# Both expert stages of a two-layer decoder: first projections with the weights as the stationary operand

## Chip, cores and metric

The kernel runs on one core of one Trainium2 chip. The metric is the device time of one execution in microseconds, as the median of several runs. A profiled execution has a time of its own and a trace, whose span goes from the first to the last instruction.

## What is computed

A decoder of two layers in f32, on x of 8 sequences x 512 rows x 256 columns: in each layer a self-attention, a cross-attention over 64 context rows and a mixture of experts, each added to x. The parts that the change touches, cut from the reference:

```python
# layer 0, experts: 8 experts, 2 of them for each row
logits = jnp.einsum('bsh,he->bse', x, router_w) + router_b
topk_p, topk_i = jax.lax.top_k(jax.nn.softmax(logits, axis=-1), 2)
for e in range(8):
    h = jax.nn.relu(jnp.einsum('bsh,hf->bsf', x, w1[e]) + b1[e])      # 256 -> 512
    y = jnp.einsum('bsf,fh->bsh', h, w2[e]) + b2[e]                   # 512 -> 256
    out = out + w[..., None] * y
# layer 1, experts: one shared expert for every row, and 2 of 8 for each row
scores = jax.nn.softmax(xt @ gate_w.T, axis=-1)
_ffn = lambda x, wg, wu, wd: jax.nn.silu(x @ wg) * (x @ wu) @ wd      # 256 -> 688 -> 256
y = sum_of_two_weighted(_ffn(xt, wg[e], wu[e], wd[e])) + _ffn(xt, sg, su, sd)
```

Every part takes the layer norm of x.

## The kernel before

x stays in SBUF as 32 tiles of 128 rows. The program is a row of stages with a barrier between them; in each stage every engine has its own list of instructions, and semaphores join them. TensorE is called PE here, VectorE DVE, ScalarE ACT, GpSimdE POOL, and SP issues most of the DMAs. "Turning" a tile is a transposition on PE into PSUM.

**First expert stage** (`l0_experts`). The rows lie sorted by expert in 71 tiles in DRAM (`slots_x`). A software pipeline runs over the tiles, four to a loop pass (`over_tiles`); one word of `g.experts` per pass tells the experts. In step i, PE projects tile i (`h_ps`, L1560: x as the loaded operand, 2 matmuls of 512 columns of w1), turns the h of tile i-1 (L1566: 4 turns), turns the x of tile i+1 (L1543) and projects the h of tile i-2 (L1575: 4 matmuls of 256 columns of w2). DVE adds b1 to h (L1613), copies x (L1598) and adds b2 to y (L1620). ACT takes relu of the turned h (L1586). SP fetches x four tiles ahead and stores y. Ahead of the pipeline SP also loads what the next attention needs (`late.sync`).

**Cross attention of layer 1** (`l1_cross_attention`). A loop over the 8 sequences. PE's list holds, for each, the attended sum, the norm's turns (L167), four output pieces (L2647 to L2655) and between these the similarity of the next sequence (L2606) and its softmax pieces.

**Router of layer 1** (`logits`). A stage of its own: norm of x, turns, and 8 matmuls of 8 columns for each sequence (L1320); meanwhile SP loads the shared expert's weights.

**Second expert stage** (`l1_ffn`). 16 shared tiles ("own"), 71 sorted tiles, 16 shared tiles, in one pipeline (`over_shared_and_sorted`); the shared tiles are written out, the sorted ones loop. In step i PE does the gate and up projections of tile i (`up_ps`, L1866: x loaded, 8 matmuls of 344 columns, in two halves), turns the h of tile i-1 (L1873: 6 turns), turns the x of tile i+1 (L1837) and does the down projection of tile i-2 (L1882: 6 matmuls of 256 columns). ACT takes silu of the gate (L1899) and copies the turned h (L1903, L1904); DVE multiplies (L1972), copies x (L1912) and takes y (L1980, L1984). Under the first shared tiles DVE picks the experts and places (`choose`), makes the normed rows (`make_sorted`, L1915, a ring of four) and POOL scatters them (L1813, two scatters for each of 32 tiles); SP loads the weights of six experts at once and of the last two when five tiles are scattered. The first sorted tile is fetched when all are scattered. Two DVE lines set the order there:

```python
after(dve, placed[t % UNROLL], 32 * (t // UNROLL))
normed(rows[:, t % UNROLL, :], t).then_inc(rows_ready, 1)
```

So DVE waits, within its own list, until the scatters of four tiles before are through.

## Time and profile before

| | |
|---|---|
| median of 3 runs | 2588.05 us (2587.41 to 2594.76) |
| the profiled execution | 2585.04 us, its span 2583.3 us |
| PE busy | 2272.6 us, 88% of the span |
| weight loads (PEld) | 1592.0 us |
| DVE busy | 1166.0 us, 45% |
| ACT busy | 705.9 us, 27% |
| POOL busy | 637.6 us, 25% |
| mean granted clock of PE | 0.93 |

The busy shares are means over stages with different bounds, so a stage has to be looked at by itself. PE's matmuls overlap: the printed duration of one is longer than the distance to the next. An f32 matmul of the program shows as two records in the trace, a turn as one. Idle times stand in brackets behind an instruction, with what ended them; where the engine named had long been done, it was something else.

### The profile page before, as it was taken

To read this page: it belongs to the slowest core of one execution; us is meant where nothing else is said; L and a number is where in the kernel's file an instruction comes from. 1 tells how busy PE (TensorE), PEld (TensorE's weight loads), DVE (VectorE), ACT (ScalarE), POOL (GpSimd) and SP (SyncE) were. 2 spreads that over 40 slices of the span, in tenths; PEclk is the share of its full clock that TensorE was granted. 3 is DMA by queue.
4 is the path that set the end of the run, shared out by engine and by line. 5 is a ranking of instruction groups with operands and counts; after the bars stand their busy time and mean duration, and the time that the engine had idled before them with its cause. 6 is when DMAs were issued, how large, how long until landed. Compare 5 with 4: busy or idle time off the path is not lost. (4 is left out here: it accounts for less than half of the span.)

```text
span 2583.3 us, 35711 instructions
## 1 busy us (share of the span) xinstructions
PE 2272.6 (88%) x10946; PEld 1592.0 (62%) x10947; DVE 1166.0 (45%) x3360; ACT 705.9 (27%) x1372; POOL 637.6 (25%) x804
## 2 busy tenths in 40 slices
PE   7996888639999578888888789898999999999998
PEld 4763555427777344555555467775677777777766
DVE  4553888633333356667666245543222222222244
ACT  2222554301111224444444322111122222222211
POOL 1112767654000223333322200105400000000053
PEclk9997999859999869999989789878999999999999
DMA  9910000222222233333333000153201111111033
GB/s 322 386 63 1 1 7 27 88 86 67 65 63 65 71 80 69 80 82 79 83 75 67 19 3 5 35 197 137 68 31 32 32 32 32 32 32 32 23 102 95
DMA packets 146745, 185.23 MB, mean 72 GB/s; under 512 B 21122, under 2 KB 114882, under 8 KB 146370
## 3 DMA queue, kind: packets, MB, share of 16 engines
q1 hardware_dynamic: 132722, 148.60, 19.9%
q0 software_dynamic: 12288, 33.57, 4.2%
q10 hardware_dynamic: 1616, 1.57, 0.2%
q8 instruction: 63, 1.03, 0.2%
q14 instruction: 56, 0.46, 0.1%
HBM read 75.42 MB, written 74.19 MB: 58 GB/s over the span
## 5 line engine op out<-in xcount | busy, mean ns | idle before, releaser
L1866 PE MATMUL e_up_ps<-e_wgu,e_xT 128*128 x1136 | 340.1, 452 | 0.0
L1972 DVE TENSOR_TENSOR e_h<-e_act_g,e_up_ps 128x344 f32<-128x344 f32 x206 | 105.6, 513 | 494.4 <-PE e_ht_ps L1873 399.1
L2405 DVE CUSTOM_DVE_ANT_0 a_s_ps<-a_s_ps,a_causal 128x512 f32<-128x512 f32 (+3 forms) x512 | 241.1, 516 | 115.9 <-PE a_s_ps L2190 107.1
L1899 ACT ACTIVATE e_act_g<-e_up_ps 128x344 f32<-128x344 f32 x206 | 94.2, 457 | 692.7 <-DVE e_h L1972 387.1
L1866 PEld LDWEIGHTS e_up_ps<-e_wgu,e_xT 128*128 128x128 f32 x1136 | 215.8, 190 | 102.2
L2329 ACT ACTIVATE a_prob<-a_st_ps 128x512 f32<-128x512 f32 (+1 forms) x384 | 197.8, 523 | 292.9 <-PE a_st_ps L2207 287.3
L1821 POOL DMA_INDIRECT e_wgu<-slots_y,slot x64 | 60.8, 949 | 654.8 <-DMA slots_y<-e_y 599.9
L2190 PE MATMUL a_s_ps<-a_ks,rf_qs 68*128 68x512 f32 (+3 forms) x512 | 155.6, 372 | 60.1 <-DVE a_most L2405 47.1
L2207 PE MATMUL a_st_ps<-rf_qs,a_ks 128*128 128x512 f32 (+3 forms) x512 | 186.5, 415 | 12.2 <-DMA rf_qs<-a_m_lo 8.9
L1882 PE MATMUL e_y_ps<-e_wd,e_hT 128*128 x852 | 195.7, 379 | 0.0
L2117 POOL TENSOR_SCALAR_AFFINE_SELECT a_prob<-a_prob 128x256 f32<-128x256 f32 x256 | 101.7, 422 | 364.2 <-ACT a_prob L2329 362.9
L1866 PE MATMUL e_up_ps<-e_own_gu,e_xT 128*128 128x344 f32 x512 | 165.8, 480 | 22.5 <-DVE e_xT L1912 17.8
L1882 PEld LDWEIGHTS e_y_ps<-e_wd,e_hT 128*128 128x128 f32 x852 | 156.3, 190 | 18.3
L2207 PEld LDWEIGHTS a_st_ps<-rf_qs,a_ks 128*128 128x128 f32 x512 | 96.0, 202 | 104.1 <-issue 44.8
L2190 PEld LDWEIGHTS a_s_ps<-a_ks,rf_qs 68*128 68x128 f32 x512 | 100.0, 207 | 94.5 <-DVE a_most L2405 71.3
L1866 PEld LDWEIGHTS e_up_ps<-e_own_gu,e_xT 128*128 128x128 f32 x512 | 102.9, 202 | 76.4 <-DVE e_xT L1912 19.4
L1560 PE MATMUL e_h_ps<-e_w,e_xT 128*128 x284 | 135.4, 599 | 2.9 <-DVE e_xT L1598 2.9
L1575 PE MATMUL e_y_ps<-e_w,e_hT 128*128 x568 | 134.2, 379 | 0.0
L1586 ACT ACTIVATE e_hT<-e_ht_ps 128x512 f32<-128x512 f32 x71 | 42.4, 597 | 292.2 <-PE e_ht_ps L1566 292.2
L1575 PEld LDWEIGHTS e_y_ps<-e_w,e_hT 128*128 128x128 f32 x568 | 102.5, 190 | 11.0
L2221 PE MATMUL a_o_ps<-a_prob,a_v 128*32 128x512 f32 (+3 forms) x1024 | 103.0, 479 | 1.4 <-POOL a_prob L2117 1.4
L1613 DVE TENSOR_TENSOR e_h<-e_h_ps,e_spare 128x512 f32<-128x512 f32 x71 | 49.1, 692 | 94.6 <-PE e_h_ps L1560 94.6
(417 smaller groups left out, 3831.3 us busy)
## 6 DMA issues: line engine op xcount, KB each, us to landing
slots_x<-zero_row SPq DMA_DIRECT2D x4, 8448.0 KB, 50.5
e_xin<-slots_x SPq DMA_DIRECT2D x142, 128.0 KB, 2.0
slots_y<-e_y SPq DMA_DIRECT2D x142, 128.0 KB, 1.7
e_w<-in_L_ffn_w SPq DMA_DIRECT2D x16, 512.0 KB, 9.5
rf_qs<-a_hi SPq DMA_DIRECT2D x32, 256.0 KB, 5.1
a_ks<-a_hi SPq DMA_DIRECT2D x32, 256.0 KB, 5.2
rf_qs<-a_lo SPq DMA_DIRECT2D x32, 256.0 KB, 6.5
a_ks<-a_lo SPq DMA_DIRECT2D x32, 256.0 KB, 7.3
```

Source lines behind the costliest of these rows:

```text
L1560: last = pe.matmul(h_ps[:, j, :], xT[:, j, k * P:(k + 1) * P], w1[:, e, k, :], start=k == 0, stop=k == KT - 1)
L1575: last = pe.matmul(y_ps[:, j, 0:D], hT[:, j, c * P:(c + 1) * P], w2[:, e, c, :], start=c == 0, stop=c == C - 1)
L1866: last = pe.matmul(up_ps[:, 2 * half_ + u_, 0:H], xT[:, j, k * P:(k + 1) * P], up[:, k, u_, half_ * H:(half_ + 1) * H], start=k == 0, stop ...
L1882: last = pe.matmul(y_ps[:, 0:D], hT[:, j, c * P:(c + 1) * P], down[:, c, :], start=c == 0, stop=c == C - 1)
L1899: act.activation(act_g[:, :], up_ps[:, 2 * half_, 0:H], ACT.Silu).then_inc(gated, 1)
L1972: dve.tensor_tensor(h[:, half_ * H:(half_ + 1) * H], act_g[:, :], up_ps[:, 2 * half_ + 1, 0:H], ALU.mult).then_inc(h_kept, 1)
L2117: below = lambda two: pool.affine_select(out=two, in_=two, compare_op=ALU.is_ge, fill=0.0, base=0, pattern=[[0, 2], [1, P]], channel_multi ...
L2190: last = pe.matmul(s_ps[:, u % 2, off:off + (t + 1) * P], qs[0:ROW_M, head, t * P:(t + 1) * P], ks[0:ROW_M, head, 0:(t + 1) * P], start=Tr ...
L2207: last = pe.matmul(st_ps[:, u % 2, off:off + S - t * P], ks[:, head, t * P:(t + 1) * P], qs[:, head, t * P:], start=True, stop=True)
L2221: last = pe.matmul(o_ps[r:r + 2 * HD, t * P:], v[:, t, gr * GH + h, :], prob[:, gr % 2, h, K_AT[t]:K_AT[t] + S - t * P], start=t == 0, sto ...
L2329: act.activation(prob[:, gr % 2, u // 3, (u % 3) * BANK:(u % 3) * BANK + cols], st_ps[:, u % 2, 0:cols], ACT.Exp).then_inc(exp_done, 1)
L2405: last = dve.tensor_tensor_reduce(s_ps[:, u % 2, off:off + cols], s_ps[:, u % 2, off:off + cols], causal[:, S - cols:], 1.0, -3.0e38, ALU. ...
```

## The change

In both expert stages the first projection is written the other way round: the weights are the loaded (stationary) operand, 128 columns at a time, and the turned x moves, 128 columns. The result comes out with the hidden dimension on the partitions, so h is not turned any more. A loaded operand is taken from a fixed address: ACT copies the weights of a sorted tile's expert there, in the first stage into two buffers (`w1_of`), in the second piece by piece into a ring of three slots, six units a tile. The gate's and up's last 48 columns share one unit. The biases of the first stage lie on the partitions now.

Moreover the router of layer 1 moves into the cross attention, whose loop is written out for the 8 sequences; a sequence is routed two to three sequences later. The shared expert's weights are loaded there, behind the first context rows. `w_sim` and `b_sim` are loaded in the first expert stage. The context projection stands behind the first similarity. The loads of the last two experts are held back piece by piece behind the scatters.

```diff
# l0_experts
+            sp.dma_start(g.w_sim[:, :, :], io["L1_xattn_w_sim"].rearrange("(f k p) -> p f k", f=3, p=P),
+                         allow_slow_non_contiguous=True).then_inc(g.sim_loaded, 16)
...
-                    for k in range(KT):
-                        last = pe.matmul(h_ps[:, j, :], xT[:, j, k * P:(k + 1) * P], w1[:, e, k, :], start=k == 0, stop=k == KT - 1)
+                    pe.wait_ge(w1_here, i + 1)
+                    for c in range(C):
+                        for k in range(KT):
+                            last = pe.matmul(h_ps[:, j, c * P:(c + 1) * P], w1_of[:, j, k, c * P:(c + 1) * P], xT[:, j, k * P:(k + 1) * P],
+                                             start=k == 0, stop=k == KT - 1)
...
-                    for c in range(C):
-                        last = pe.transpose(ht_ps[:, 1 - j, c * P:(c + 1) * P], h[:, 1 - j, c * P:(c + 1) * P], g.ident[:, :])
...
+                    after(act, h_done, i - 1)
+                    act.activation(w1_of[:, j, :, :], w1[:, experts[place + 2], :, :], ACT.Copy).then_inc(w1_here, 1)
# l1_ffn
+    UPS, FULL, SLOTS = F + PAD + LAST, (C - 1) * P, 3
+    OWN_UNITS = ((0, P), (2 * P, 3 * P), (UPS, UPS + P), (UPS + 2 * P, UPS + 3 * P), (4 * P, 5 * P), (UPS + 4 * P,))
...
+                behind = lambda n: None if rows is None else rows + 2 * n
+                after_rows(behind(0))
                 sp.dma_start(wgu[:, e, :, 0, :], io["L1_ffn_wg"][e].rearrange("(k p) f -> p k f", p=P)).then_inc(done, 16)
+                after_rows(behind(1))
...
-                                last = pe.matmul(up_ps[:, 2 * half_ + u_, 0:H], xT[:, j, k * P:(k + 1) * P],
-                                                 up[:, k, u_, half_ * H:(half_ + 1) * H], start=k == 0, stop=k == KT - 1)
+                    for unit, own_at in enumerate(OWN_UNITS):
+                        if not is_own(i, looped):
+                            pe.wait_ge(copied, (i - FRONT) * COPIES + copies_until(unit))
+                        bank, first = UNIT_BANK[unit]
+                        for n, at in enumerate(own_at):
                             for k in range(KT):
+                                weights = own_gu[:, k, at:at + P] if is_own(i, looped) else slot_of(unit)[:, k, n * P:(n + 1) * P]
+                                last = pe.matmul(up_ps[:, j, bank, (first + n) * P:(first + n + 1) * P], weights, xT[:, j, k * P:(k + 1) * P],
+                                                 start=k == 0, stop=k == KT - 1)
+                        last.then_inc(up_done, 1)
...
+            def copy_weights(i, e, looped, units):
+                for unit in units:
...
+                    act.wait_ge(up_done, i * UNITS + unit + 1 - SLOTS)
+                    for to, half_, at, n in UNIT_COPIES[unit]:
+                        act.activation(slot_of(unit)[:, :, to:to + n], wgu[:, e, :, half_, at:at + n], ACT.Copy).then_inc(copied, 1)
...
+                if sorted_tile:
+                    copy_weights(i, experts[place + 2], looped, range(SLOTS))
                 if looped or 1 <= i <= N:
+                    gate(i - 1, 1 - j)
+                if sorted_tile:
+                    copy_weights(i, experts[place + 2], looped, range(SLOTS, UNITS))
# l1_cross_attention
+                turn_routed(b - 3, 1)
                 if ahead:
                     norm.tensor(b + 1, free=[(ac_kept, b + 1)], buf=1 - j)
                 output(b, j, 0)
                 if ahead:
                     similarity(b + 1, 1 - j)
+                logit(b - 3)
...
+                turn_routed(b - 2, 0)
```

Three places in the order of the program show what moves. The first is PE's list in the loop of sorted tiles (the end of a tile and the start of its down projection; an x with a number stands for so many matmuls of the program in a row; `ht` is the turned h, `ring` and `rows` are the slots with the copied weights). Before:

```order
L1866 ISA
L1866 MATMUL e_up_ps<-e_wgu,e_xT 128x344
L1873 MATMUL e_ht_ps<-ident,e_h 128x128 x6
L1832 ISA
L1837 MATMUL e_xt_ps<-ident,e_xin 128x128 x2
L1882 ISA
L1882 MATMUL e_y_ps<-e_wd,e_hT 128x256
```

And the same piece of the changed program:

```order
L1774 MATMUL e_up_ps<-e_xT,e_ring 128x128 x4
L1769 REGISTER_ALU
L1774 MATMUL e_up_ps<-e_xT,e_rows 128x128 x2
L1737 ISA
L1742 MATMUL e_xt_ps<-ident,e_xin 128x128 x2
L1784 ISA
L1784 MATMUL e_y_ps<-e_wd,e_hT 128x256
```

The six turns of h are gone from between the up part and the turns of x, and the up part is made of groups of four matmuls (the last one of two) of 128 columns.

The second is ACT's list in the same loop, one tile (`act_g` is the gate's silu). Before:

```order
L1897 ISA
L34 REGISTER_ALU
L1899 ACTIVATE e_act_g<-e_up_ps 128x344
L1897 REGISTER_ALU
L34 REGISTER_ALU
L1899 ACTIVATE e_act_g<-e_up_ps 128x344
L1903 ACTIVATE e_hT<-e_ht_ps 128x512
L1904 ACTIVATE e_hT<-e_ht_ps 128x256
```

Now, from the second copy of a tile on:

```order
L1804 ACTIVATE e_ring<-e_wgu 128x512
L1804 ISA
L1804 ACTIVATE e_rows<-e_wgu 128x512
L1809 ACTIVATE e_hT<-e_up_ps 128x512
L1810 REGISTER_ALU
L1811 ACTIVATE e_hT<-e_up_ps 128x128
L1812 ACTIVATE e_hT<-e_up_ps 48x128
L1802 REGISTER_ALU
L1804 ISA
L1804 ACTIVATE e_ring<-e_wgu 128x512
L1802 REGISTER_ALU
L1804 ISA
```

The gate of the tile before stands between the third and the fourth unit's copies.

The third is PE's list where the cross attention ends. Before, behind the last output piece:

```order
L2655 MATMUL c_out_ps<-c_w,c_prodT 128x256 x2
L2508 UNCONDITIONAL_BRANCH
L1302 UNCONDITIONAL_BRANCH
L1308 MATMUL r_logit<-ident,r_gate_rows 128x8 x2
L167 MATMUL r_turn<-ident,r_xn 128x128 x16
L1320 MATMUL r_logit<-r_gate,r_xnT 128x8 x8
```

And now:

```order
L2639 MATMUL c_out_ps<-c_w,c_prodT 128x256 x2
L2653 MATMUL c_routed_ps<-ident,r_xn 128x128 x4
L2662 MATMUL c_routed_ps<-c_gate,r_xnT 128x8 x8
L2653 MATMUL c_routed_ps<-ident,r_xn 128x128 x8
L2662 MATMUL c_routed_ps<-c_gate,r_xnT 128x8 x8
L2653 MATMUL c_routed_ps<-ident,r_xn 128x128 x8
L2662 MATMUL c_routed_ps<-c_gate,r_xnT 128x8 x8
L2475 UNCONDITIONAL_BRANCH
L1729 UNCONDITIONAL_BRANCH
L1742 MATMUL e_xt_ps<-ident,e_xin 128x128 x2
```

The stage of its own is gone; logits of three sequences are left behind the last output piece, and the first turn of the second expert stage follows.

## Rows read from the trace of the kernel before

**Rows 1.** Busy time by stage: stretch, us, PE, PEld, DVE, ACT, POOL busy, clock, DMA

```profile
545.00:870.00 325.00, 295.11 (x1282) 206.35 (x1282) 114.23 (x256) 43.39 (x73) 46.47 (x48) 0.96 0.20 64
...
1652.00:1703.00 51.00, 41.08 (x194) 40.46 (x194) 30.91 (x131) 8.94 (x11) 13.48 (x31) 0.53 0.12 42
1703.00:1850.00 147.00, 127.98 (x513) 92.58 (x514) 57.49 (x157) 25.47 (x59) 60.14 (x64) 0.91 0.49 170
1850.00:2400.00 550.00, 549.86 (x2447) 417.42 (x2446) 121.07 (x271) 113.66 (x272) 2.06 (x3) 1.00 0.10 33
```

**Rows 2.** PE in order of time, sorted loop: start us, us, instruction, tile, xcount

```profile
1907.78 4.79 PE L1866 MATMUL e_up_ps<-e_wgu,e_xT 128*128 x16
1912.41 0.82 PE L1873 MATMUL e_ht_ps<-ident,e_h 128*128 128x128 f32 x6
...
1913.28 2.76 PE L1882 MATMUL e_y_ps<-e_wd,e_hT 128*128 x12
1915.88 4.79 PE L1866 MATMUL e_up_ps<-e_wgu,e_xT 128*128 x16
```

**Rows 3.** PE in order of time, one tile of the first expert stage

```profile
591.14 1.88 PE L1560 MATMUL e_h_ps<-e_w,e_xT 128*128 x4
592.86 0.60 PE L1566 MATMUL e_ht_ps<-ident,e_h 128*128 128x128 f32 x4
...
593.51 1.89 PE L1575 MATMUL e_y_ps<-e_w,e_hT 128*128 x8
595.24 1.88 PE L1560 MATMUL e_h_ps<-e_w,e_xT 128*128 x4
```

**Rows 4.** PE in order of time, cross attention of layer 1, from period to period

```profile
1570.24 1.09 PE L167 MATMUL c_turn<-ident,c_xn 128*128 128x128 f32 x8 [1.31 <-ACT c_acT L2719]
...
1573.33 1.89 PE L2606 MATMUL c_sim_ps<-c_key,c_xnT 128*128 x16
1575.06 0.65 PE L2647 MATMUL c_out_ps<-c_cw,c_attT 128*128 x2
...
1588.23 1.09 PE L167 MATMUL c_turn<-ident,c_xn 128*128 128x128 f32 x8 [1.30 <-ACT c_acT L2719]
```

**Rows 5.** PE in order of time, from the last output to the first shared tile

```profile
1649.70 1.03 PE L2655 MATMUL c_out_ps<-c_w,c_prodT 128*128 128x256 f32 x4
...
1663.25 3.42 PE L1320 MATMUL r_logit<-r_gate,r_xnT 128*128 128x8 f32 x16
...
1697.20 3.55 PE L1320 MATMUL r_logit<-r_gate,r_xnT 128*128 128x8 f32 x16 [0.38 <-DVE e_L L1355]
...
1705.38 7.19 PE L1866 MATMUL e_up_ps<-e_own_gu,e_xT 128*128 128x344 f32 x16 [0.61 <-DVE e_xT L1912]
```

**Rows 6.** Order of time at the start of the cross attention: SP's issue, DVE's wait

```profile
1478.25 0.41 SPq L2549 DMA_DIRECT2D c_w_sim<-in_L_xattn_w_sim  x1
...
1484.92 0.29 DVE L2731 TENSOR_SCALAR c_w_wide<-ones,c_w_sim 128x128 f32<-128x128 f32 x1 [7.68 <-DMA c_w<-in_L_xattn_W_qv]
```

**Rows 7.** ACT's groups: xcount | busy us, mean ns of one | idle before

```profile
L1903 ACT ACTIVATE e_hT<-e_ht_ps 128x512 f32<-128x512 f32 x103 | 60.9, 592 | 1.3 <-PE e_ht_ps L1873 1.3
...
L1904 ACT ACTIVATE e_hT<-e_ht_ps 128x256 f32<-128x256 f32 x103 | 40.2, 390 | 0.0
L1016 ACT ACTIVATE e_spare<-e_spare 128x1024 f32<-128x1024 f32 x32 | 33.6, 1051 | 4.6 <-POOL e_spare L843 4.6
```

**Rows 8.** Order of time among the shared tiles: DVE, POOL, PE

```profile
1784.08 0.51 DVE L1972 TENSOR_TENSOR e_h<-e_act_g,e_up_ps 128x344 f32<-128x344 f32 x1 [8.26 <-DMA c_gate_bias<-in_L_ffn_router_b]
...
1752.68 1.11 POOL L1813 DMA_INDIRECT slots_x<-e_wd,slot  x1 [49.28 <-DVE slot L1237]
...
1850.44 0.96 POOL L1813 DMA_INDIRECT slots_x<-e_rows,slot  x1 [0.30 <-issue]
1851.71 0.96 POOL L1813 DMA_INDIRECT slots_x<-e_rows,slot  x1 [0.30 <-issue]
...
1856.36 0.44 PE L1837 MATMUL e_xt_ps<-ident,e_xin 128*128 128x128 f32 x2
```

More of the change, by code:

```diff
@@ L209, in setup @@
     g.tile_rows = sb("tile_rows", [1, SLOT_TILES], I32)
+    g.w_sim, g.b_sim = sb("w_sim", [P, 3, KT]), sb("b_sim", [P, 1])
+    g.sim_loaded = ctx.enter_context(nc.semaphore("sim_loaded"))
     g.slots_x = nc.dram_tensor("slots_x", [(E * EXPERT_TILES + E) * P, D], F32, kind="Internal").ap()
@@ L1486, in gpsimd, with l0_experts @@
         pool.wait_ge(consts, ROW_CONSTS)
-def l0_experts(nc, g, w1, w2, b1, b2, loaded, biases, late):
+def l0_experts(nc, io, g, w1, w2, b1, b2, loaded, biases, late):
     F = 2 * D
@@ L1752, in own_no, with slot_of @@
             return i if i < FRONT else i - SLOT_TILES
+        def slot_of(unit):
+            return ring[:, unit % SLOTS] if unit % SLOTS < SLOTS - 1 else rows[:, 0:KT, :]
         def x_at(i, j):
@@ L1773, in _ @@
                 sp.wait_ge(placed[t % UNROLL], 32 * (t // UNROLL + 1))
-            for e in range(E - LATE, E):
-                load(e, late_loaded)
+            for n, e in enumerate(range(E - LATE, E)):
+                load(e, late_loaded, EARLY + 2 * PIECES * n)
             def fetch(i, j):
@@ L1891, in _ @@
             act.activation(r.EX[:, :, :], r.L[:, :, :], ACT.Exp).then_inc(r.exp_done, 1)
+            experts = []
+            def copy_weights(i, e, looped, units):
+                for unit in units:
+                    if not looped and i == FRONT and unit == SLOTS - 1:
+                        for n in range(UNROLL):
+                            act.wait_ge(placed[n], 32 * NT // UNROLL)
+                    act.wait_ge(up_done, i * UNITS + unit + 1 - SLOTS)
+                    for to, half_, at, n in UNIT_COPIES[unit]:
+                        act.activation(slot_of(unit)[:, :, to:to + n], wgu[:, e, :, half_, at:at + n], ACT.Copy).then_inc(copied, 1)
@@ L1894, in steps @@
                 j = place % 2
-                if looped or i < N:
-                    for half_ in range(2):
-                        act.wait_ge(up_done, 4 * i + 2 * half_ + 1)
-                        after(act, h_kept, 2 * i + half_)
-                        act.activation(act_g[:, :], up_ps[:, 2 * half_, 0:H], ACT.Silu).then_inc(gated, 1)
+                sorted_tile = looped or FRONT <= i < BACK
+                if place == 0 and sorted_tile:
+                    if not looped and i == FRONT:
+                        act.wait_ge(r.placed, 2)
+                        act.wait_ge(loaded, 16 * 4 * (E - LATE))
+                        act.wait_ge(late_loaded, 16 * 4 * LATE)
+                    experts[:] = load_experts(act, g, u - FRONT_GROUPS)
@@ L2663, in _ @@
             turn_attention(0)
+            project_context()
             weighted_mean(0, 0)
@@ L2666, in _ @@
             pe.wait_ge(b_loaded, 16)
-            def body(b, j):
-                ahead = within(b + 1)
+            for b in range(B):
+                j, ahead = b % 2, within(b + 1)
                 attended(b)
+                turn_routed(b - 3, 1)
                 if ahead:
@@ L2711, in _ @@
             norm.scalar(0)
+            act.wait_ge(gate_turned, 1)
+            act.activation(gate[:, :, :], routed_ps[:, 0:KT * E].rearrange("p (k e) -> p k e", k=KT), ACT.Copy).then_inc(gate_kept, 1)
+            act.wait_ge(ready, 4)
             exponentials(0)
@@ L2714, in _ @@
             keep_attT(0)
-            def body(b, j):
+            for i in range(2):
+                keep_context(i)
+            for b in range(B):
+                j = b % 2
                 act.wait_ge(ac_done, b + 1)
@@ L2770, in _ @@
             shifts(0)
-            def body(b, j):
+            for b in range(B):
+                j = b % 2
                 dve.wait_ge(hbar_done, b + 1)
@@ L2797, in body @@
                     dve.tensor_tensor(xt, out_ps[:, i, :].rearrange("p (t d) -> p t d", t=2), xt, ALU.add).then_inc(x_done, 1)
-            over_pairs(dve, body)
+            routed_stats(B - 1)
+            for r in range(B - 3, B):
+                keep_logits(r)
+            dve.wait_ge(l_kept, B)
 def build(nc, io, out):
```

390 lines of the change are left out of this document (200 added, 190 removed).

## The prediction

> **What bounds the kernel now.** I read the busy time by stage first, to see which engine sets each stage that the diff touches; then TensorE (PE) in order of time, one period of each loop; then the idle time ahead of single instructions at the stage borders. In both expert stages PE is the bound: 295.11 of 325 us between 545 and 870, where VectorE (DVE) is busy 114.23 and ScalarE (ACT) 43.39, and 549.86 of 550 us in the sorted loop of the last stage, with the clock at 1.00 [rows 1]. A cycle that PE saves there shortens the stage, as long as the other engines keep up. Two stretches are different: the router stage of 51 us runs at a granted clock of 0.53, and the 16 shared tiles ahead of the sorted loop have PE busy only 127.98 of 147 us at 0.91 [rows 1].
>
> The printed mean of one PE instruction is a latency and overlaps the next one, so I take cadences: the time from one burst's first start to the next burst's first start. One f32 matmul is two passes (two records). In the sorted loop a tile takes 8.10 us: 16 passes of 344 columns in 4.63 us (0.289 each), 8 turns (six of h, two of x, one record each, 128 columns on 128 loaded columns) in 0.87 (0.109 each), 12 passes of 256 columns in 2.60 (0.217 each) [rows 2]. In the first expert stage a tile takes 4.10 us: 4 passes of 512 columns in 1.72 (0.430 each), 6 turns in 0.65, 8 passes of 256 in 1.73 [rows 3].
>
> **The price of a new pass.** The change makes the weights stationary, so a pass moves 128 columns and each one loads 128 new columns. The trace has no such f32 pass. Columns alone: from 256 to 512 columns a pass grows by 0.213 us, so 128 columns are 0.106. The load alone: 16 passes of 64 columns on a 128x128 load take 1.73 us, 0.108 each, though their columns would take half of that [rows 4]. So the lower end is 0.108, where load and columns hide each other, and the upper end 0.215, where they run in series. The nearest row is the turn, with both sizes 128: 0.109 [rows 2, 3]. I take 0.109. There are 44 such passes for each of 103 tiles and 16 for each of 71, 5,668 in all, so each ns of error is 5.7 us.
>
> **Sorted loop and last shared tiles.** A tile's new PE time is 44 x 0.109 = 4.80, two turns of x 0.22 and the unchanged 2.60: 7.62 us, against 8.10. The six turns of h (0.65) go and the up part grows by 0.17. 71 x 0.48 = -34 us; the 16 shared tiles behind them -8.
>
> ACT now copies the weights: seven copies of 2,752 elements a tile. With 0.592 for 512 elements, 0.390 for 256 and 1.051 for 1,024 from SBUF [rows 7], they come to 4 x 0.59 + 0.47 + 0.26 + 0.39 = 3.5 us (352 and 96 elements by the slope between the rows); with three activations (0.59, and 0.29 twice for 128 by the same slope) 4.7 of 7.62. A unit of eight passes takes PE 0.87 us and a copy 0.6, and the copy for unit u+3 waits for unit u, so two units (1.74) cover it. The place to look is the gate of the tile before, queued between copies 2 and 3: it ends about 2.1 us after the up part; unit 3 of the next tile starts 2.82 + 2.6 us after it. Nothing stalls. If that cover went, each tenth of a us would cost 7 us. DVE's three multiplications stand behind y's copy and are wanted only a whole tile later.
>
> **First expert stage.** 16 x 0.109 + 0.22 + 1.73 = 3.69 against 4.10: 71 x 0.41 = -29 us. ACT needs 1.05 + 0.59 of 3.69. DVE's x copy, in line behind the bias addition, now has y's 1.73 and the two turns as cover, 0.44 less than before; with DVE busy a third of the stage [rows 1] I cost it at 0. SP issues w_sim and b_sim ahead of the fifth tile's fetch, 0.41 us for the first [rows 6]: 0 to +2, taken +1. The bias loads have the whole stage before as cover.
>
> **Router folded into cross attention.** From the last output burst (1649.70 plus 1.03) to the first shared tile at 1705.38 are 54.7 us [rows 5]. The last 4.6, from the end of the last logits at 1700.75, remain. Of the rest stays a tail: the last sequence's statistics, rows, turns and logits cannot begin before its x is final. The old stage needed 15.9 us from 1650.73 to the end of its first logits at 1666.67 [rows 5]; the same chain with a smaller norm and two older sequences in line: 12 to 18, taken 14. Gone: 36 us. Inside the loop five sequences gain 8 turns (0.87) and 16 logit passes at the 0.108 of the short pass (1.74), one gains 0.44: 13.5. A period is 17.99 us with 1.31 idle ahead of the norm's turns [rows 4], and one half of the turns stands just there: 5 x 0.44 = 2.2 is hidden. Net +11. At the start DVE waits 7.68 us for transfers that are now older [rows 6]; but the context projection moves behind the first similarity, so of that I take 4 (0 to 7.7). Sum -29.
>
> **Shared tiles ahead of the loop.** From 1705.38 to the turn of the first sorted tile at 1856.36 are 151.0 us [rows 5, 8]; 15 periods and one up part with h's turns make 126.8, so 24 are stalls and slow clock. One stall is DVE's, 8.26 us ahead of a multiplication whose inputs are ready (the DMA named there had long been done), soon after the two late experts' loads went out [rows 8], and PE waits with it; pacing those loads behind the rows may free it or not. The work itself gives 15 x 0.48 = -7. A floor holds it back: POOL's 64 scatters take 1.27 us each when they run on, 81 us, and ran from 1752.68 to 1852.64 [rows 8], so at most 19 us can go before the fetch of the first sorted tile is late instead. I take -10, from -19 to +10 (another stall like the one above).
>
> **Sum.** -34 - 8 - 29 + 1 - 29 - 10 - 1 (h's turns off the very end) = -110. The profiled execution took 2585.04 us (span 2583.3); that is 3 below the median of the three runs shown, 2588.05. 2585 - 110 = **2475 us**. About 0.3% (8 us) is what a measurement of this kernel can tell from no change.
>
> **The rivals.**
> *Loads that are only partly hidden (slower).* With 128 columns on 128 loaded ones neither is longer than the other, so any jitter shows, and unlike a turn these are true f32 weights. Against it: the turns have just these sizes and keep 0.109 [rows 2]; true f32 weights keep 0.108 under 64 columns [rows 4]. It decides from 110 / 5.67 = 19 ns, a pass of 0.128; halfway to the series price, 0.162, it gives 5,668 x 0.053 = +300: 2775 us. The Trainium skill, in "TensorE: Matmul & The Clock Gate", section "Back-to-back issue gap", speaks for it: in a stream of load and matmul pairs both set the spacing, and at 128 columns it gives about 81 ns where the isolated formula gives 56. As an estimate that ratio on 0.109 makes 0.159 a pass. The rows on turns do not show it. Chance 0.06.
>
> *ACT or a semaphore paces the sorted loop.* For it: ten activations a tile where four stood, registers to compute for each, a ring of three. Against: 4.7 of 7.62 us. If the loop stays at 8.10, the 42 us of the last stage are lost: 2517. Chance 0.10.
>
> *The stalls of the shared tiles stay or grow.* The waits of DVE for scatters are still in line ahead of its next x copy. The front gives +10 for -10: 2495. Chance 0.15.
>
> *The router costs inside what it saved outside.* Its six ACT instructions and DVE's statistics of each sequence sit ahead of work that PE waits for; if each of six sequences loses 3 us: 2493. Chance 0.13.
>
> *The change does not do what it says:* unit waits at each sorted tile eat the gain of both expert stages, -39 stays from router and front alone and a few us of new waits with it: about 2550. Chance 0.03.
>
> **How the numbers follow.** Forecast 0.53: 2475. The range takes the front's better end and the lower pass price (-9 - 6, and -4 from the start and tail) down to 2455, and reaches up over the router and front cases to the paced loop: 2455 to 2515. Faster by over 0.3% holds in all cases but the first rival and a corner of the last: 0.92; within 0.3%: 0.02; slower: 0.06.
>
> **What would show it.** Right: a sorted period of 7.6 us with 44 up passes in 4.8; a first-expert period of 3.7; cross attention with the logits inside and 18 us or so from its last output to the first shared tile; ACT near 60% busy in the loop. Wrong: an up part of 5.3 us or more with PE never idle (loads not hidden); PE idle ahead of up passes and released by ACT's copies; idle gaps of several us among the shared tiles; a cross attention period well over 20.6 us.

## The result and the profile after

The changed kernel takes 2521.57 us (median of 10 runs, 2511.38 to 2536.31); the kernel before took 2590.63 beside it (2579.78 to 2608.35). The ratio is 0.9735, 95% interval [0.9704, 0.9766]: 69 us less, where 110 were forecast. The median lies 6.6 us above the end of my range. The profiled execution took 2518.28 us (span 2516.5, mean clock 0.933), 66.8 less than the profiled execution before.

Cut at the same events in both traces (each the start of a first or last burst on PE), the two executions differ like this:

| stretch | before, us | after, us | change | forecast |
|---|---|---|---|---|
| first expert stage, first turn to first matmul of self-attention | 300.3 | 274.1 | -26.2 | -28 |
| self-attention of layer 1 (unchanged code) | 607.6 | 599.6 | -8.0 | 0 |
| cross attention and router, to the first shared tile's up part | 228.9 | 211.5 | -17.4 | -29 |
| shared tiles ahead of the loop, to the first sorted up part | 153.8 | 163.7 | +9.9 | -10 |
| sorted loop, first to last up pass | 570.8 | 545.3 | -25.5 | -34 |
| shared tiles behind it, to the last up pass | 136.0 | 137.2 | +1.2 | -8 |
| the rest (start and end) | 585.9 | 585.1 | -0.8 | -1 |

Self-attention is no work of the change: in the 16 kernels below, which all have the same code there, it took 599.7 to 619.5 us. That alone makes one execution of this program differ from the next by some 20 us.

The busy time by stretch of the changed kernel, with the columns of [rows 1]:

```profile
545.00:840.00 295.00, 268.10 (x1846) 252.16 (x1846) 113.86 (x254) 114.04 (x142) 46.09 (x47) 0.95 0.22 71
...
1628.00:1653.00 25.00, 16.38 (x82) 13.86 (x80) 6.32 (x22) 9.20 (x16) 3.73 (x7) 0.64 0.02 4
1653.00:1817.00 164.00, 135.51 (x907) 126.85 (x908) 60.48 (x170) 15.68 (x48) 64.67 (x64) 0.89 0.46 157
1817.00:2362.00 545.00, 545.00 (x4101) 523.29 (x4100) 143.98 (x356) 310.30 (x707) 0.00 (x0) 1.00 0.11 33
2362.00:2500.00 138.00, 131.18 (x937) 122.63 (x936) 58.87 (x142) 14.60 (x48) 58.29 (x62) 0.95 0.29 82
```

In the sorted loop PE is never idle and ACT, with its copies, is busy 310 of 545 us (57%): ACT does not pace it. The trouble stands in the third line: among the shared tiles ahead of the loop PE is idle for 28 of 164 us, although its work there is shorter than before.

PE in order of time in the sorted loop (start, length of the burst, instruction, tile, number of passes), to be read beside [rows 2]:

```profile
2342.30 1.95 PE L1774 MATMUL e_up_ps<-e_xT,e_ring 128*128 128x128 f32 x16
...
2347.21 0.38 PE L1742 MATMUL e_xt_ps<-ident,e_xin 128*128 128x128 f32 x2
2347.42 2.76 PE L1784 MATMUL e_y_ps<-e_wd,e_hT 128*128 x12
2350.02 1.17 PE L1774 MATMUL e_up_ps<-e_xT,e_ring 128*128 128x128 f32 x9
```

From 2342.30 to 2347.21 are 44 passes in 4.91 us, 0.1116 each; the period is 7.72 us (8.10 before, 7.62 forecast). The first expert stage, beside [rows 3]:

```profile
589.33 1.95 PE L1461 MATMUL e_h_ps<-e_xT,e_w_of 128*128 128x128 f32 x16
591.11 0.38 PE L1443 MATMUL e_xt_ps<-ident,e_xin 128*128 128x128 f32 x2
591.33 1.89 PE L1471 MATMUL e_y_ps<-e_w,e_hT 128*128 x8
593.06 1.17 PE L1461 MATMUL e_h_ps<-e_xT,e_w_of 128*128 128x128 f32 x9
```

Its period is 3.73 us (4.10 before, 3.69 forecast), its 16 passes 0.1113 each. From the last output of cross attention to the first shared tile, beside [rows 5]:

```profile
1629.26 1.03 PE L2639 MATMUL c_out_ps<-c_w,c_prodT 128*128 128x256 f32 x4
...
1636.87 3.58 PE L2662 MATMUL c_routed_ps<-c_gate,r_xnT 128*128 128x8 f32 x16 [0.69 <-ACT r_xnT L2719]
...
1644.42 3.58 PE L2662 MATMUL c_routed_ps<-c_gate,r_xnT 128*128 128x8 f32 x16 [0.69 <-ACT r_xnT L2719]
1652.24 0.66 PE L1742 MATMUL e_xt_ps<-ident,e_wd 128*128 128x128 f32 x2 [4.25 <-DVE e_wd L1839]
1653.51 7.65 PE L1774 MATMUL e_up_ps<-e_xT,own_gu 128*128 128x128 f32 x44 [0.61 <-DVE e_xT L1836]
```

The tail, from the last output's end (1630.3) to the last logits' end (1648.0), is 17.7 us; the logits take 3.58 us here and 1.8 inside the loop, at a granted clock of 0.50, the 1.2 GHz level.

Now the place where the forecast broke. The shared tiles ahead of the loop, in order of time, from POOL, PE, DVE and ACT:

```profile
1701.12 1.10 POOL L1718 DMA_INDIRECT slots_x<-e_wd,slot  x1 [49.52 <-DVE slot L1239]
...
1713.82 5.02 PE L1774 MATMUL e_up_ps<-e_xT,own_gu 128*128 128x128 f32 x30 [4.17 <-issue]
...
1724.61 0.37 PE L1774 MATMUL e_up_ps<-e_xT,own_gu 128*128 128x128 f32 x1 [1.86 <-issue]
1725.34 0.56 PE L1774 MATMUL e_up_ps<-e_xT,own_gu 128*128 128x128 f32 x1 [0.36 <-issue]
...
1727.44 0.37 PE L1774 MATMUL e_up_ps<-e_xT,own_gu 128*128 128x128 f32 x1 [0.33 <-issue]
...
1719.68 0.42 DVE L1906 TENSOR_TENSOR x_rows<-e_y_ps,x_rows 128x256 f32<-128x256 f32 x1 [5.92 <-remote]
...
1719.74 0.60 ACT L1809 ACTIVATE e_hT<-e_up_ps 128x512 f32<-128x512 f32 x1 [18.75 <-remote]
```

An up part is 44 passes that wait for nothing once they have begun. This one, from 1713.82, runs 30 passes and then issues them one to three at a time, 0.7 to 2.8 us apart, until 1733: 19 us where 4.9 would do. DVE and ACT sit idle until the same moment (1719.7), with a releaser that the profile does not know. The same happens behind the loop: from 2393.56 to 2406 the passes come singly, and DVE's next copy comes after 15.50 us of idle time.

Laying POOL's indirect DMAs beside these gaps gives the pattern that the rest of this study tests. POOL issues one every 1.27 us, in runs broken by waits for rows. In both traces every run of 12 or more in this stage (before: 22 from 1752.68, 12 from 1805.77, 16 from 2452.59; after: 16 and 6 nearly joined from 1701.12, 12 from 1740.68, 12 from 1772.33, 16 from 2383.51) goes with a gap of several us that lasts until near the run's end or up to 3.7 us beyond it. In the runs of 12 and 16 the gap begins 6 to 10 us into the run. No run of 4 or 6 has a gap of over 3 us that no work explains. The 8.26 us of DVE in [rows 8] is such a gap: it begins 23 us into the run of 22 and ends behind it.

The same mark stands where the change has no part. In the first layer's routing POOL scatters 21 times without a pause (from 515.22 before, from 514.69 after), and DVE waits there with no releaser that the profile knows. In the changed kernel, one of its lines early in that run and then the two long waits:

```profile
518.36 0.19 DVE L665 TENSOR_TENSOR r_POS<-c_seq,r_base 128x32 f32<-128x32 f32 x1 [1.84 <-PE c_seq L658]
...
531.12 0.19 DVE L1073 TENSOR_TENSOR r_L<-c_seq,c_gate_bias 128x32 f32<-128x32 f32 x1 [11.27 <-issue]
...
544.56 0.19 DVE L665 TENSOR_TENSOR r_POS<-c_seq,r_base 128x32 f32<-128x32 f32 x1 [6.25 <-remote]
```

In all 18 traces of this study, before and after included, the last of these waits takes 6.25 to 12.53 us, for 1.84 or 1.85 early in the run. None of the kernels below takes that run apart.

**Theories.** A: long runs of POOL's indirect DMAs hold up the issue and signals of the other engines. B: PE's written-out code, now 44 passes a tile, is supplied too slowly. C: the late experts' loads collide with it. Beside them the router's 12 us and the pass price are open.

### The profile page after: what moved, and what is told of

Same layout as the page of the kernel before. It is cut to its first block and busy times, and to the rows that moved or that the text cites. A ratio compares the mean times of both kernels' runs of the same rounds, so it can differ in the third digit from the quotient of the medians.

```text
span 2516.5 us, 41779 instructions
## 1 busy us (share of the span) xinstructions
PE 2199.5 (87%) x13780; PEld 1758.0 (70%) x13781; DVE 1181.2 (47%) x3431; ACT 962.1 (38%) x1878; POOL 642.1 (26%) x820
## 5 line engine op out<-in xcount | busy, mean ns | idle before, releaser
L1774 PE MATMUL e_up_ps<-e_xT,e_ring 128*128 128x128 f32 x2272 | 276.7, 275 | 0.0
L1774 PEld LDWEIGHTS e_up_ps<-e_xT,e_ring 128*128 128x128 f32 x2272 | 270.6, 192 | 3.7
L1809 ACT ACTIVATE e_hT<-e_up_ps 128x512 f32<-128x512 f32 x103 | 61.5, 597 | 412.1 <-PE e_y_ps L1784 264.4
L1804 ACT ACTIVATE e_ring<-e_wgu 128x512 f32 (+2 forms) x355 | 180.9, 531 | 76.1 <-PE e_up_ps L1774 74.3
L1774 PE MATMUL e_up_ps<-e_xT,own_gu 128*128 128x128 f32 x1408 | 178.7, 289 | 28.4 <-DVE e_xT L1836 14.9
L1774 PEld LDWEIGHTS e_up_ps<-e_xT,own_gu 128*128 128x128 f32 x1408 | 175.3, 204 | 34.6 <-DVE e_xT L1836 16.8
L1836 DVE COPY e_xT<-e_xt_ps 128x256 f32<-128x256 f32 x103 | 43.7, 425 | 331.4 <-PE e_xt_ps L1742 288.5
L1461 PEld LDWEIGHTS e_h_ps<-e_xT,e_w_of 128*128 128x128 f32 x1136 | 139.4, 194 | 7.1 <-DVE e_xT L1503 3.6
L1461 PE MATMUL e_h_ps<-e_xT,e_w_of 128*128 128x128 f32 x1136 | 140.3, 277 | 2.7 <-DVE e_xT L1503 2.7
L1774 PE MATMUL e_up_ps<-e_xT,e_rows 128*128 128x128 f32 x852 | 118.3, 275 | 0.0
```

The costliest lines, as they stand in the source:

```text
L1461: last = pe.matmul(h_ps[:, j, c * P:(c + 1) * P], w1_of[:, j, k, c * P:(c + 1) * P], xT[:, j, k * P:(k + 1) * P], start=k == 0, stop=k == ...
L1774: last = pe.matmul(up_ps[:, j, bank, (first + n) * P:(first + n + 1) * P], weights, xT[:, j, k * P:(k + 1) * P], start=k == 0, stop=k == K ...
L1804: act.activation(slot_of(unit)[:, :, to:to + n], wgu[:, e, :, half_, at:at + n], ACT.Copy).then_inc(copied, 1)
L1809: act.activation(hT[:, j, 0:BANK], up_ps[:, j, 0, :], ACT.Silu).then_inc(gated, 1)
```

## The experiments

Each kernel is the changed kernel with the edit shown; ratios are to the kernel before, run on the same chip. "Front" is the stretch from first shared to first sorted up part, "back" from last sorted to last shared up pass, each in that kernel's profile. The front of kernels that leave it alone came out at 158.3 to 163.7, and two profiles of one kernel (all_parts, all_again) differ by 5 us there, so smaller differences between fronts say nothing.

| kernel | median, us | ratio [95%] | front | back |
|---|---|---|---|---|
| changed_again | 2525.28 | 0.9773 [0.9748, 0.9798] | 161.3 | 136.5 |
| plain_scatter | 2484.45 | 0.9605 [0.9557, 0.9653] | 125.4 | 135.8 |
| unpaced | 2520.98 | 0.9776 [0.9732, 0.9819] | 163.8 | 137.0 |
| front_window | 2519.77 | 0.9770 [0.9736, 0.9804] | 154.1 | 136.7 |
| front_gaps | 2523.68 | 0.9770 [0.9728, 0.9812] | 162.6 | 135.9 |
| early_slots | 2518.23 | 0.9753 [0.9724, 0.9783] | 159.2 | 135.9 |
| short_gathers | 2514.60 | 0.9719 [0.9684, 0.9755] | 159.0 | 123.5 |
| first_stage_back | 2541.09 | 0.9837 [0.9793, 0.9882] | 160.9 | 136.8 |
| proj_fill | 2517.13 | 0.9747 [0.9713, 0.9782] | 158.3 | 136.3 |
| warm_tail | 2519.09 | 0.9740 [0.9689, 0.9791] | 161.9 | 136.8 |
| paced_both | 2508.65 | 0.9701 [0.9663, 0.9740] | 152.1 | 123.5 |
| paced_four | 2508.99 | 0.9696 [0.9655, 0.9737] | 149.1 | 123.5 |
| all_parts | 2502.19 | 0.9699 [0.9665, 0.9734] | 147.5 | 123.5 |
| all_again (the same) | 2501.68 | 0.9679 [0.9653, 0.9705] | 152.4 | 123.5 |
| no_long_runs | 2479.08 | 0.9599 [0.9574, 0.9625] | 124.3 | 123.5 |
| mended | 2514.91 | 0.9715 [0.9684, 0.9746] | 156.8 | 138.6 |

**Scatters without GpSimd (plain_scatter).**

```diff
 @block.gpsimd
-            for t in range(NT):
-                    pool.indirect_dma_start(g.slots_x, ... g.slot[:, t, c:c + 1] ...)
 @block.sync
+            for t in range(NT):
+                    sp.dma_start(rows_x[2 * t + c], x_at(t, 0) if t < EARLY else rows[:, t % UNROLL, :])
```

> Leaves out: the 64 scatters of GpSimd ahead of the sorted loop; SyncE writes the same rows with plain transfers to fixed places instead, so the rows of a sorted tile are not those of its expert. Everything on TensorE, VectorE and ScalarE stays. Theory A (long runs of GpSimd's indirect DMAs hold up the other engines): no idle of several us is left among the 16 shared tiles ahead of the loop, so that first up part to first sorted turn is 16 periods of 7.72, 124 to 130 us where the changed kernel took 160.9: about 2488 us in all; the stall among the shared tiles behind the loop stays. Theory B (TensorE's written-out code, now 44 passes a tile, is fetched too slowly): the one-by-one passes and the idle gaps stay, 155 to 165 us, no change in the time. Theory C (the two late experts' loads collide with something): gaps stay where those loads run.

The front took 125.4 us, and the ratio is 0.013 below the changed kernel's 0.9735 (0.017 below the 0.9773 of changed_again), as A has it. What the up passes waited for in the whole run, matmuls and weight loads counted together, first in the changed kernel, then here (releaser: us, times):

```profile
  issue: 29.9, 24
```

```profile
  issue: 1.0, 1
```

The two counts overlap: of the 29.9 us, 13.4 are the matmuls' (11 times) and 16.6 the weight loads'. The 1.0 us left is a weight load ahead of the very first up pass; the matmuls have none. PE's program is the same in both: B alone falls. The profile counts what is loaded as program in queues of its own (packets, MB, share of 16 engines), in the changed kernel for PE:

```profile
q8 instruction: 72, 1.18, 0.2%
```

The Trainium skill ("Runtime: NRT & Kernel Launch", section "Instruction fetch mechanics") says that an engine's program is streamed in 16 KiB blocks while it runs, at a cost that is mostly hidden; by plain_scatter the trace agrees, as no matmul of an up part waits there for issue.

B could still hold together with A, if POOL's DMAs made PE's program late. For the broken up part it does not. That q8 is PE's I take from its pace: in the written-out shared tiles 98 to 138 matmul records lie between one packet and the next, whether these are 12 or 38 us apart. These are all the queues that moved something from 1699 to 1735:

```profile
q0 software_dynamic: 1056, 2.88, 21.9%
q1 hardware_dynamic: 1264, 2.11, 21.2%
q14 instruction: 1, 0.01, 0.1%
```

PE got no block of program in that time (q8's next packet starts at 1735.4), and its passes ran in one piece again from 1732.3. Behind the loop one q8 packet does fall into the stall (at 2396.3), so there only the run short_gathers, below, speaks against it.

Two things are not separated in plain_scatter. Its transfers are issued by another engine and go to consecutive rows, so either could matter. And POOL's own floor goes as well: 47.6 us until the places are known, 81 of scatters and 6.4 from the last one to the first sorted up part make 135, an estimate from the changed kernel's trace. So of the 36 to 38 us gained in front some 26 to 28 are hold-up and 10 are that floor.

**The late loads (unpaced).**

```diff
-                load(e, late_loaded, EARLY + 2 * PIECES * n)
+                load(e, late_loaded)
```

> The two late experts' loads go out at once, as before the change, and not one piece behind every second tile's rows. Theory C (these loads collide with the scatters or with instruction loading): the stretch ahead of the loop changes, by 5 to 15 us. Theory A: the loads have no part in the stalls; within 3 us, the idle gaps at the long runs of scatters as before.

Front 163.8, the gaps at runs of 22 and 12 as before: C falls, and the pacing of the loads, a part of the change, neither frees nor costs anything that can be seen.

**A pause after six (front_gaps), a limit on what is under way (front_window).**

```diff
             (front_gaps, behind each tile's two scatters)
+                if t % 3 == 2:
+                    pool.wait_ge(placed[t % UNROLL], 32 * (t // UNROLL + 1))
             (front_window, ahead of them)
+                if t >= 2:
+                    pool.wait_ge(placed[(t - 2) % UNROLL], 32 * ((t - 2) // UNROLL + 1))
```

> GpSimd waits after every third tile (6 scatters) until the last of them has landed, so no run ahead of the loop is longer than 6. If the length of a run is what holds the others up: no one-by-one passes and no idle of over 3 us inside the shared tiles; the scatters themselves take 11 times (7.6 + about 2.5) = 111 us from the moment the places are known, so the stretch from first up part to first sorted turn stays near 160 us, with TensorE's idle time now in one piece ahead of the first sorted turn. If the length of a run is not it: gaps stay spread over the shared tiles, and the stretch grows to 170 or more.

> GpSimd issues a tile's two scatters only when those of the tile two before have landed: at most 4 are under way, but it need not pause. If the number under way (a backlog) is what holds the others up: the stalls go, and the stretch ahead of the loop shrinks from 161 to 140 to 150 us. If it is GpSimd's unbroken issuing: runs of 12 and more stay, with the stalls behind them, and the time stays within 0.5%.

With the pause, POOL in order of time runs six and stops 1.7 us, and PE runs its 44 passes in one piece in every tile; most of its idle time has a releaser again:

```profile
1731.74 0.96 POOL L1718 DMA_INDIRECT slots_x<-e_rows,slot  x1 [0.30 <-issue]
1734.44 1.01 POOL L1718 DMA_INDIRECT slots_x<-e_rows,slot  x1 [1.73 <-DMA slots_x<-e_rows,slot]
...
1741.12 5.18 PE L1776 MATMUL e_up_ps<-e_xT,own_gu 128*128 128x128 f32 x44 [0.46 <-issue]
...
1774.25 5.18 PE L1776 MATMUL e_up_ps<-e_xT,own_gu 128*128 128x128 f32 x44 [3.23 <-DVE e_xT L1838]
```

With at most four under way but no pause, runs of 16 remain, and so do single passes:

```profile
1781.51 0.47 PE L1786 MATMUL e_y_ps<-own_d,e_hT 128*128 128x256 f32 x1 [0.23 <-issue]
1782.19 0.48 PE L1786 MATMUL e_y_ps<-own_d,e_hT 128*128 128x256 f32 x1 [0.22 <-issue]
...
1790.60 6.80 PE L1776 MATMUL e_up_ps<-e_xT,own_gu 128*128 128x128 f32 x44 [2.72 <-DVE e_xT L1838]
```

So a limit on the number under way does not cure it (front 154.1, 4 us under the lowest of the untouched ones), and a pause in which all of them land does. Yet front_gaps gains no time, as expected: with pauses the scatters themselves last 106 us (1716.20 to 1822.50) from the moment the places are known, and PE and DVE wait for them instead, in pieces of 0.5 to 6.0 us at ten places and not in one piece as expected. The front is bound by POOL either way.

**Fewer gathers at once (short_gathers).**

```diff
-                after(pool, used, t - GATHERS + 1)      # GATHERS = 8
+                after(pool, used, t - RING + 1)         # RING = 3
```

> GpSimd may gather only 3 tiles ahead of the combination where it was 8, so its first run behind the loop is 6 indirect DMAs and not 16. Theory A: the stall among the shared tiles behind the loop (15.5 us ahead of one copy, then an up part at half clock) goes or shrinks to under 3 us; 10 to 15 us less than the changed kernel, about 2509. Theories B and C: the stall stays, no change, or a few us more if the gathers come late.

The back took 123.5 us, 16 periods of 7.72, with no such gap; so A holds behind the loop as well. Less of it reached the time (2514.60 for some 2509 expected): behind the last up pass the kernel needed 24.3 us and not 16.8, since DVE's last combinations wait for their gathers:

```profile
2504.64 1.01 DVE L1888 SCALAR_TENSOR_TENSOR x_rows<-e_wgu,share,x_rows 128x256 f32<-128x256 f32 x2 [2.56 <-DMA e_wgu<-slots_y,slot]
```

**The first expert stage alone put back (first_stage_back):** the expert loop, its biases and their places from the kernel before, some 40 lines, with this core:

```diff
-                        for k in range(KT):
-                            last = pe.matmul(h_ps[:, j, c * P:(c + 1) * P], w1_of[:, j, k, c * P:(c + 1) * P], xT[:, j, k * P:(k + 1) * P],
+                    for k in range(KT):
+                        last = pe.matmul(h_ps[:, j, :], xT[:, j, k * P:(k + 1) * P], w1[:, e, k, :], start=k == 0, stop=k == KT - 1)
```

> The first expert stage alone as it was before the change (moving weights, results turned), the rest as changed. My working in the prediction says +29 us (71 times 0.41), the period in the trace of the changed kernel says 71 times 0.37 = +26: 2547 to 2551. Below +15 would mean that the stage's gain is partly given back in a later stage.

0.9837 against 0.9735 and 0.9773 of the changed kernel: 17 to 26 us, with intervals of some 10 us either way on each, where 26 to 29 were expected. Its trace has the period of 4.10 and 302.2 us for the stage, 28 more. The stage's gain stays a gain; how much of the 28 reaches the time these runs cannot tell.

**Cross attention's start (proj_fill) and the router's tail (warm_tail).**

```diff
             (proj_fill)
+            project_context(0)
             turn_least(0)
             spread_least(0)
             turn_attention(0)
-            project_context()
+            project_context(4)
             (warm_tail)
+            def keep_busy(n):
+                for _ in range(n):
+                    pe.matmul(sim_ps[:, 0:P], w[:, 2, 0, 0:P], w[:, 2, 1, 0:P], start=True, stop=True)
```

> Cross attention: half of the context projection goes right behind the first similarity, ahead of the three small steps that wait for VectorE and ScalarE. If the 7 us that TensorE waits between the first similarity and the projection are free time: the first weighted mean ends 4 to 8 us sooner, 2513 to 2517. If instead the chain over VectorE and ScalarE sets the start: within 2 us of the changed kernel, 2520 to 2524.

> The changed kernel with 25 matmuls of 128x128 on 128 columns added in the last two sequences' router chain, in the places where TensorE waits for ScalarE; their result is not used. If the slow clock is what makes this tail 17.7 us long: the two logit bursts take 1.9 us each and not 3.6, and the tail ends 3 to 6 us sooner. If the chain over VectorE and ScalarE sets it: the tail is as long or 1 to 3 us longer.

In proj_fill the time from the end of self-attention's projection to the first attended context is 31.2 us for 33.6: 2.4 less, not 4 to 8. And it is lost again at once: the first period, from 1479.15 to 1499.00, takes 19.85 us at a granted clock of 0.90 where the changed kernel has 17.83 at 1.00, and the whole stretch to the first shared tile is 211.8 us (211.5). The half of the projection that fills the gap takes 6.36 us there, most of it at the 1.2 GHz level, and the first 4 us of that period run at this level again.

The added matmuls of warm_tail are 19 and not the 25 of its expectation: 3, and 8 for each of two sequences (38 records in the trace). The logits keep their 1.95 us and the tail is 13.1 us for 17.7, at a granted clock of 1.00 for 0.64:

```profile
1647.88 1.95 PE L2662 MATMUL c_routed_ps<-c_gate,r_xnT 128*128 128x8 f32 x16
...
1652.91 1.95 PE L2662 MATMUL c_routed_ps<-c_gate,r_xnT 128*128 128x8 f32 x16
```

That is 4.6 us, of which the time (0.9740) can show nothing. The tail was long because of the slow clock.

**All together.** paced_both joins short_gathers, proj_fill and a pause after six; the places are known a tile sooner (early_slots), and the first ten tiles' rows are the shared tiles' own (ROWS_AT is 7 there). paced_four pauses after eight; all_parts and all_again are paced_four with the matmuls of warm_tail; no_long_runs is plain_scatter with short_gathers and warm_tail. mended is all_parts with another rule for the gathers.

```diff
             (early_slots)
-    CHOOSE_AT, COUNT_AT, ROWS_AT, ROWS_EACH, COMBINE_AT = 0, 3, 5, 3, BACK + 3
+    CHOOSE_AT, COUNT_AT, SHARES_AT, ROWS_AT, ROWS_EACH, COMBINE_AT = 0, 2, 4, 4, 3, BACK + 3
             (paced_both, besides)
-    GATHERS, LATE, EARLY, PIECES = 8, 2, 5, 3
+    GATHERS, RING, LATE, EARLY, PIECES = 8, 3, 2, 10, 3
+                if t % 3 == 2:
+                    pool.wait_ge(placed[t % UNROLL], 32 * (t // UNROLL + 1))
             (paced_four, besides)
-                if t % 3 == 2:
+                if t % 4 == 3:
             (mended)
-                after(pool, used, t - RING + 1)
+                after(pool, used, max(t - GATHERS + 1, (2 * t - 3) // 3))
```

> The choices are counted one shared tile sooner, so the places of the rows are known, and the scatters begin, one period (7.7 us) sooner. If GpSimd's scatters bound the stretch ahead of the loop: it shrinks by 6 to 8 us (161 to 154), about 0.3% of the whole. If the stalls only move: within 3 us.

> All together: places known one shared tile sooner; the first ten tiles' rows are the shared tiles' own (they stay where they are until scattered), so VectorE makes 22 rows and not 27; GpSimd pauses after every 6 scatters until the last has landed; gathers 3 tiles ahead; half of the context projection behind the first similarity. Theory A: no idle of over 3 us that no row explains; scatters take 64/6 x (7.3 + 1.7) = 97 us from about 40 us after the first up part, so the stretch from there to the first sorted up part is 140 to 148 us (163.7 in the changed kernel); back 124 (137.2); start -2. Together -30 to -38 us against the changed kernel, a ratio of 0.958 to 0.962 to the kernel before. If VectorE's waits for rows that have not landed hold TensorE instead: stretch 155, ratio 0.966.

> The same with a pause after every 8 scatters (10 us of issuing). If a run of 8 is still short enough: the stretch is 3 to 5 us shorter than with pauses after 6. If the hold-up begins within a run of 8: gaps without a releaser come back among the shared tiles, and the stretch is longer.

> The kernel with pauses after every 8 scatters, 3 gathers ahead, earlier places and the split context projection, and the 25 added matmuls in the router's tail. If the parts add up as in their own profiles: first up part to first sorted up part 149, behind the loop 123.6, tail 13 us; -14.7 - 13.6 - 4.6 - 2 = -35 us against the changed kernel's profile, a ratio of 0.960 to the kernel before. If what the parts save is lost again in other waits: 0.968 to 0.972, as the two paced kernels.

> Leaves out the same as the kernel with plain scatters: rows go to fixed places ahead of the sorted loop. With it gathers only 3 tiles ahead, and the added matmuls in the router's tail. If the stalls and the slow tail are the whole of what the forecast missed and are as large without the profiler: 38 + 14 + 5 = 57 us less than the changed kernel, a ratio of 0.951 to 0.953 to the kernel before, and 2463 or so, below the forecast of 2475. If part of the stalls is an effect of profiling: 0.958 to 0.965.

> The changed kernel itself on the same chip, as the base of the other two: a ratio of 0.970 to 0.977.

> The kernel with all mended parts, beside the changed kernel on one chip. If the trace's saving is real: 30 to 35 us under the changed kernel. If only a part of the stalls is there without the profiler: 8 to 20 us.

> The kernel with all mended parts, its gathers now getting ahead by one tile a step up to 8, so that no run is longer than 8 and the last combinations find their rows. If the end's wait was the difference between trace and time: last up part to the end 17 us and not 24.7, behind the loop still 123.5; 6 to 8 us less than the kernel with all parts, a ratio of 0.963 to 0.966. If a run of 8 or of 6 a step stalls TensorE again: behind the loop 130 or more, and no gain.

early_slots alone moved the stalls: its scatters began 39.8 us behind the first up part and not 47.6, but its first run was 22 scatters (as in changed_again), and the front stayed at 159. With pauses as well, the front fell to 147 to 152, short of the 140 to 148 expected of paced_both (152.1), because DVE now waits 2 to 6 us for rows to land at nine places, and PE with it. Three runs of six in paced_both hold DVE up besides: its copy of x starts 2.4 to 2.7 us behind the turn that it needs. In paced_four single passes came back late in a run of eight (from 1787.37 to 1797.28; PE broken up from 1795, some 8 us into it), while DVE's copy of x was 2.7 us late already at 1790.20. The ratios of the kernels with pauses, 0.968 to 0.970, are those of their expectations' worse cases: the end takes 24 us in place of 16.5.

On one chip the changed kernel took 2525.28, all_again 2501.68 and no_long_runs 2479.08. The last is 46 us less. Its trace says 161.3 - 124.3 = 37 in front, 13 in the back, 4.6 in the tail, and 24 - 16.8 = 7 given back at the end by late gathers: 47.5. So the medians lose what the trace shows, in that size; my 57 had left out the end. For all_again the same sum is 8.9 + 13 + 4.6 - 7.9 = 18.6, and 23.6 were measured, below the 30 to 35 expected. Each run on record lists a span and a granted clock, so whether the stalls are as long when nothing at all is recorded is not shown.

mended put the end right (16.8 us) but lost the back. Two rows come free in one step, so its second run became 12 gathers, and PE, in order of time under POOL's first and last of that run, was held up again:

```profile
2390.19 0.95 POOL L1728 DMA_INDIRECT e_wgu<-slots_y,slot  x1 [7.94 <-DVE x_rows L1890]
...
2404.17 0.94 POOL L1728 DMA_INDIRECT e_wgu<-slots_y,slot  x1 [0.30 <-issue]
...
2403.79 0.38 PE L1786 MATMUL e_y_ps<-own_d,e_hT 128*128 128x256 f32 x1 [0.73 <-issue]
2404.50 1.56 PE L1786 MATMUL e_y_ps<-own_d,e_hT 128*128 128x256 f32 x3 [0.33 <-issue]
```

Two runs of six that followed, only 1.6 us apart and without waiting for a landing, ended in 4.17 us of idle time too. The back took 138.6 us for 123.5. The edit failed, and by failing it speaks for A once more: a run of 12 where short_gathers had 6 and then 4 with pauses of 3 us, and the stall is back. The fastest kernel that computes everything is all_again, 24 us under the changed kernel on the same chip.

## Why the prediction missed

- **The price of a pass (0.109) was a little low.** Measured: 0.1116 in the sorted loop, where ACT copies, and 0.1113 in the first expert stage. The added 2.6 ns on 44 passes, over 103 tiles, and 2.3 on 16, over 71, make 14 us: the sorted loop 8 short of its -34, the first expert stage 2 short, the rest among the shared tiles. The turn was the nearest row, but not the same thing. The rival of partly hidden loads is not borne out: 128 columns on 128 loaded ones stay 5% above the columns alone (0.106). Nor is the 0.159 that I estimated from the Trainium skill's "TensorE: Matmul & The Clock Gate", section "Back-to-back issue gap" (81/56 of 0.109 is 0.158).
- **ACT as the pace of the sorted loop** was rightly left out: 57% busy, and PE without a gap.
- **Shared tiles ahead of the loop (-10): the step that failed.** It came to +9.9. I read the 8.26 us of [rows 8] as one stall of DVE that pacing the loads might free. Those loads had been issued from 1766.75 to 1774.02, which [rows 8] does not show. The runs show that pacing does nothing (unpaced), and that the stalls belong to POOL's unbroken runs of scatters (plain_scatter: 125.4 us without them). I used POOL's 81 us as a floor on time, and did not ask what the same 81 us do to the other engines. Shorter tiles did not bring the scatters forward either: the places were known 47.3 us after the first up part before, and 47.6 after. The rival "stalls stay or grow" was this, at 0.15, priced in the front alone.
- **Shared tiles behind the loop (-8): +1.2.** The same cause, a run of 16 gathers; without it (short_gathers) the stretch is 123.5, 12.5 less than before.
- **Router folded in (-29): -17.4.** The tail took 17.7 us and not 14, for its logits ran at half clock (warm_tail: 13.1); with the 0.9 us more behind it, 4.6 short. The start, of which I took 4, gained nothing: the first weighted mean began 31.6 us behind self-attention before and 31.8 after, as the projection moved behind the similarity into a stretch at clock 0.5 to 0.8. Inside the loop 13.9 us came for 11; one of the long periods (22.52, between two of 20.9) ran at 0.92.
- **First expert stage (-29, w_sim +1)**: mechanism and size held, -26.2.
- Self-attention gave back 8 us by chance. The errors, 1.8 + 11.6 + 19.9 + 8.5 + 9.2 - 8 = 43, carry 2475 to the profiled 2518. Without that luck the profile would have stood at 2526. The range's upper end, 2515, was also 2 us under the 2517 of the paced loop that it was to reach.

What stays open is how POOL's runs reach the other engines. It is neither PE's code alone (B) nor the loads (C), and four under way at most did not cure it (front_window), where letting all land every six did in front_gaps and nearly did in paced_both. DVE and ACT stop as well as PE, and PE's single passes come some 0.7 us apart. Whether they share a path for descriptors or signals with POOL wasn't tried.

## What to carry to other kernels

When two engines are idle at once and the profile names no releaser, look at what a third engine does without a pause: here runs of 12 and more back-to-back indirect DMAs of GpSimd marked the place, and runs of eight the beginning of it. Break such runs up by waiting until all has landed, and count the pauses as the price: the stretch here was then bound by the DMAs themselves, so begin them earlier. The run of 21 in the first layer's routing is such a place, and none of these kernels tried it. And look at the granted clock of the place that work is folded into: the old router stage had 0.53 and the tail 0.64, and the logits took 3.58 us in the tail for 1.8 in the loop.

## What the runs showed of the hardware

- Runs of 12 to 22 indirect DMAs on GpSimd (one every 1.27 us) went with idle time on TensorE, VectorE and ScalarE that no row explains, up to 15.50 us on VectorE; in the runs of 12 and 16 it began 6 to 10 us into the run. Runs of 4 with pauses of 3.0 us had none (short_gathers), nor had runs of 6 with a pause of 1.7 us and more in which all land in front_gaps; in paced_both three such runs held VectorE up by 2.4 to 2.7 us. When SyncE issued the same 64 transfers as plain ones, no matmul of an up part waited for issue, where 13.4 us had been lost so.
- Most such stalls cost a second time: of the four in the changed kernel's shared tiles, three were followed by an up part at the lower clock, of 7.49, 7.93 and 8.06 us in place of 5.07.
- 19 small matmuls whose result nobody reads, in gaps of 0.3 to 0.8 us, shortened a chain by 4.6 us, because the work between them ran at 2.4 GHz (granted clock 1.00) and not in part at 1.2 (0.64).
